# PV in fp32 on two 64-column halves of the tensor engine, with scores and QKV products on such halves

**Trace summary.** The page is one execution under the profiler, slowest core; times in us unless marked ns, Lnnn a source line. Parts: engine busy times, 40 slices in busy tenths (PEclk is TensorE's granted clock), DMA queues, the critical chain, the costliest instruction groups (busy, mean ns, idle before and its releaser), DMA issues.

```text
span 2768.6 us, 41832 instructions
## 1 busy us (share of the span) xinstructions
PE 2734.0 (99%) x14674; PEld 1401.1 (51%) x14674; DVE 1990.4 (72%) x2803; ACT 1480.9 (53%) x2174; POOL 611.0 (22%) x420
## 2 busy tenths in 40 slices
PE   6999999999999999999999999999999999999999
PEld 3444444444444444444444444447566575756656
DVE  7899888899999888888888899953535334353421
ACT  4777777777777777777777777721111112111110
POOL 2552352224323222322332220200000000000000
PEclk9999999999999999999999999999999999999999
DMA  7512311223322122222222243041120202112000
GB/s 224 97 35 68 75 30 30 49 58 69 72 57 53 35 64 69 71 69 71 76 73 73 56 128 105 24 145 58 35 79 14 92 15 78 43 50 69 23 18 18
DMA packets 257261, 177.87 MB, mean 64 GB/s; under 512 B 172585, under 2 KB 210671, under 8 KB 256409
## 3 DMA queue, kind: packets, MB, share of 16 engines
q1 hardware_dynamic: 256826, 175.85, 24.0%
q10 hardware_dynamic: 288, 0.04, 0.0%
HBM read 96.23 MB, written 40.80 MB: 49 GB/s over the span
## 4 chain that ended last, share of the span: by engine, by line
PE 94%; DVE 3%; ACT 1%; SPq 1%; DMA 1%; issue 0%; POOL 0%; DVEq 0%; ACTq 0%
PE at_ps L1852 18%; PE at_ps L1201 16%; PE at_ps L1198 16%; PE at_ps L1189 16%; PE at_ps L1878 15%; PE at_ps L1220 10%; DVE at_plo L972 1%; PE at_ps L1871 1%; PE at_ps L1814 1%; PE at_ps L1831 1%; PE at_ps L1906 0%; DMA st_wm_first<-in_L_cond_b_mod 0%; PE at_ps L216 0%; SPq L475 0%; ACT at_aff L781 0%
## 5 line engine op out<-in xcount | busy, mean ns | idle before, releaser
L972 DVE TENSOR_TENSOR at_plo<-at_p 128x1024 fp32r<-128x1024 f32 x1024 | 1236.8, 1239 | 170.6 <-ACT at_p L751 167.0
L751 ACT ACTIVATE at_p<-at_ps 128x1024 f32<-128x1024 f32 x1024 | 1038.7, 1028 | 403.8 <-PE at_ps L1189 401.7
L1201 PE MATMUL at_ps<-at_plo,at_vr 128*37 128x512 f32 x2048 | 1072.1, 591 | 0.0
L1198 PE MATMUL at_ps<-at_p,at_v 128*73 128x512 bf16 x2048 | 796.5, 389 | 1.8 <-DVE at_plo L972 1.2
L620 POOL TENSOR_TENSOR at_tssq<-at_tssq,power 128x8 f32<-128x8 f32 x112 | 278.0, 2483 | 921.1 <-DVE at_tssq L915 920.5
L1852 PE MATMUL at_ps<-ml_w2s,ml_hid 128*128 128x288 f16 x3348 | 414.9, 286 | 0.0
L1878 PE MATMUL at_ps<-ml_xhi,ml_w 128*128 128x512 f16 x1296 | 381.9, 379 | 0.0
L1852 PEld LDWEIGHTS at_ps<-ml_w2s,ml_hid 128*128 128x128 f16 x3348 | 327.5, 98 | 82.0
L1198 PEld LDWEIGHTS at_ps<-at_p,at_v 128*73 128x73 f16 x2048 | 232.6, 114 | 247.4 <-DVE at_plo L972 9.0
L1201 PEld LDWEIGHTS at_ps<-at_plo,at_vr 128*37 128x37 f32 x2048 | 233.5, 114 | 220.6
L1189 PE MATMUL at_ps<-at_qk_even 109*128 (+1 forms) x1024 | 309.2, 383 | 4.9 <-ACT at_p L751 4.6
(11 more groups left out here) (189 smaller groups left out, 2226.6 us busy)
## 6 DMA issues: line engine op xcount, KB each, us to landing
head_sums<-at_oT SPq DMA_DIRECT2D x256, 72.0 KB
ml_held<-head_sums SPq DMA_DIRECT2D x64, 256.0 KB
at_xy<-in_L_cond_w SPq DMA_DIRECT2D x34, 288.0 KB
w_halves<-at_wq SPq DMA_DIRECT2D x68, 144.0 KB
at_xy<-in_x SPq DMA_DIRECT2D x32, 288.0 KB, 2.9
ml_x<-in_x SPq DMA_DIRECT2D x8, 1152.0 KB, 5.6
out<-ml_x SPq DMA_DIRECT2D x7, 1152.0 KB, 4.5
ml_held<-head_rden SPq DMA_DIRECT2D x24, 216.0 KB
```

Source lines behind the costliest of these rows:

```text
L751: act.activation(p[:, s % NP, :], ps[:, 2 * (s % 2):2 * (s % 2) + 2, :].rearrange("p a n -> p (a n)"), ACT.Exp).then_inc(exp_done, 1)
L972: nc.vector.tensor_tensor(plo[:, s % NP, :], p[:, s % NP, :], high, ALU.subtract).then_inc(plo_ready, 1)
L1198: nc.tensor.matmul(acc[0:VW, bass.ds((U % 2) * CH, CH)], v16[:, h % 2, 2 * s + a, 0:VW], high, start=(s == 0 and a == 0), stop=False, skip ...
L1201: last = nc.tensor.matmul(acc[0:RW, bass.ds((U % 2) * CH, CH)], vr[:, h % 2, 2 * s + a, 0:RW], plo[:, s % NP, a * CH:(a + 1) * CH], start= ...
```

**Starting point.**

| | before |
|---|---|
| time, median of 3 runs | 2,771.49 us |
| span of the profiled execution | 2,768.6 us |
| PE busy | 2,734.0 us (99%) |
| DVE busy | 1,990.4 us (72%) |
| ACT busy | 1,480.9 us (53%) |
| POOL busy | 611.0 us (22%) |
| PE busy, 130 to 1,800 us | 1,666.4 of 1,670 us |
| PE busy, 1,800 to 2,768 us | 965.5 of 968 us |

**Task.**

```python
mod = swish(c) @ w_mod + b_mod
sh_msa, sc_msa, g_msa, sh_mlp, sc_mlp, g_mlp = split(mod, 6, axis=1)
xn = _ln(x) * (1 + sc_msa[:, None, :]) + sh_msa[:, None, :]
qkv = xn @ w_qkv + b_qkv
qkv = qkv.reshape(B, N, 3, NH, HD).transpose(2, 0, 3, 1, 4)
q, k, v = (qkv[0], qkv[1], qkv[2])
q = _ln(q, g_q)
k = _ln(k, g_k)
attn = softmax(einsum('bhqd,bhkd->bhqk', q, k) * HD ** (-0.5), axis=-1)
o = einsum('bhqk,bhkd->bhqd', attn, v)
o = o.transpose(0, 2, 1, 3).reshape(B, N, H) @ w_proj + b_proj
x = x + g_msa[:, None, :] * o
xn2 = _ln(x) * (1 + sc_mlp[:, None, :]) + sh_mlp[:, None, :]
h = gelu(xn2 @ w1 + b1, approximate=True)
x = x + g_mlp[:, None, :] * (h @ w2 + b2)
```

**Modification.** PV becomes one fp32 product for each key tile, on v with a column of ones (37 columns): the even key tile writes partitions 0 to 36 and the odd one 64 to 100, which are two 64-column halves of the array. The vector engine adds the two halves once for a unit. The low part of p, the copies of v on GpSimd, and the second store of the sums with its load and addition in the MLP stage are gone. Each score and QKV product is written as two with 64 columns of weights. The loops of the tensor engine's program are unrolled.

```diff
             def scores(G, U, h, qc, s):
                 for a in range(2):
-                    last = nc.tensor.matmul(ps[:, 2 * (s % 2) + a, :], qk[0:SW, GH + h, (2 * s + a) * P:(2 * s + a + 1) * P],
-                                            qk[0:SW, h, bass.ds(qc * CH, CH)], start=True, stop=True)
+                    for c in range(0, P, HP):
+                        key = (2 * s + a) * P + c
+                        last = nc.tensor.matmul(ps[c:c + HP, 2 * (s % 2) + a, :], qk[0:SW, GH + h, key:key + HP],
+                                                qk[0:SW, h, qc * CH:(qc + 1) * CH], start=True, stop=True)
                 last.then_inc(scores_ready, 1)
...
-                pe.wait_ge(plo_ready, U * STEPS + s + 1)
+                pe.wait_ge(exp_done, U * STEPS + s + 3)
+                bank = slice((U % 2) * CH, (U % 2 + 1) * CH)
                 for a in range(2):
-                    high = p[:, s % NP, a * CH:(a + 1) * CH].bitcast(BF16).rearrange("p (n t) -> p n t", t=2)[:, :, 1]
-                    nc.tensor.matmul(acc[0:VW, bass.ds((U % 2) * CH, CH)],
-                                     v16[:, h % 2, 2 * s + a, 0:VW], high,
-                                     start=(s == 0 and a == 0), stop=False, skip_group_check=True)
-                    last = nc.tensor.matmul(acc[0:RW, bass.ds((U % 2) * CH, CH)],
-                                            vr[:, h % 2, 2 * s + a, 0:RW],
-                                            plo[:, s % NP, a * CH:(a + 1) * CH],
-                                            start=False, stop=(s == STEPS - 1 and a == 1), skip_group_check=True)
+                    last = nc.tensor.matmul(acc[a * HP:a * HP + RW, bank], v32[:, (G % 2) * NT + 2 * s + a, h, :], p[:, s % NP, a * CH:(a + 1) * CH],
+                                            start=(s == 0), stop=(s == STEPS - 1))
                 last.then_inc(pv_done, 1)
...
                 for n in some:
-                    l, rhs = ops[n]
-                    last = nc.tensor.matmul(tile_bank(X, 0, 3 * GW), l, rhs[:, g * 3 * GW:(g + 1) * 3 * GW],
-                                            start=(n == 0), stop=(n == len(ops) - 1))
+                    for c, ops in zip(range(0, P, HP), halves_of):
+                        l, rhs = ops[n]
+                        last = nc.tensor.matmul(tile_bank(X, 0, 3 * GW)[c:c + HP], l, rhs[:, g * 3 * GW:(g + 1) * 3 * GW],
+                                                start=(n == 0), stop=(n == count - 1))
...
-            def keep_oT(U):
-
-                act.wait_ge(pv_done, U * STEPS + 1)
-                act.wait_ge(oT_stored, (U + 1) * OS)
-                act.copy(oT[:, :], acc[0:VW, bass.ds(((U + 1) % 2) * CH, CH)]).then_inc(oT_ready, 1)
...
+            def keep_sums(U):
+
+                bank = bass.ds(((U + 1) % 2) * CH, CH)
+                dve.wait_ge(pv_done, U * STEPS + 1)
+                dve.wait_ge(oT_ready, U - 1 + OT)
+                nc.vector.tensor_copy(half[:, :], acc[HP:HP + RW, bank]).then_inc(half_ready, 1)
+                dve.wait_ge(half_ready, U)
+                dve.wait_ge(oT_stored, (U + 1) * OS)
+                nc.vector.tensor_tensor(oT[:, :], acc[0:RW, bank], half[:, :], ALU.add).then_inc(oT_ready, 1)
...
-                    high = p[:, s % NP, :].bitcast(BF16).rearrange("p (n t) -> p n t", t=2)[:, :, 1]
-
-                    nc.vector.tensor_tensor(plo[:, s % NP, :], p[:, s % NP, :], high, ALU.subtract).then_inc(plo_ready, 1)
+                    if s == LAG and not first:
+                        keep_sums(U)
```

More of the change, by code:

```diff
@@ L7 @@
 F32 = mybir.dt.float32
-F32R = mybir.dt.float32r
 F16 = mybir.dt.float16
-BF16 = mybir.dt.bfloat16
 I32 = mybir.dt.int32
@@ L33 @@
 QK = 2 * GH
-VW = 2 * HD + 1
-VP = VW + 1
 RW = HD + 1
-RP = RW + 1
+HP = P // 2
 SW = 3 * HD + 1
@@ L48 @@
 OT = 2
-OS = 3 * 16
+OS = 2 * 16
 def bcast(ap, axis, n):
@@ L79, in __init__ @@
         self.wm_mid = sb("wm_mid", [P, 4 * H], F32, 117504)
-        self.wm_tail = sb("wm_tail", [P, 4 * H], F32, 126720)
+        self.wm_tail = sb("wm_tail", [P, 4 * H], F32, 127232)
         self.rows = (sb("rows_first", [P, KC * P], F32, 103168), sb("rows_rest", [P, KC * P], F32, 207104))
@@ L83, in __init__ @@
         self.b2_rows = sb("b2_rows", [P, H], F32, 164096)
[L84 to L89, removed]
+        self.sT = sb("sT", [P, KC, 32], F32, 157440)
+        self.cT, self.eT, self.rT = (sb(n, [P, KC, B], F32, 158080 + 64 * i) for i, n in enumerate(("cT", "eT", "rT")))
+        self.gain2 = sb("gain2", [P, 2, HD], F32, 158272)
+        self.bound = sb("bound", [P, 2], F32, 158592)
+        self.mean = [sb(f"mean{g}", [P, self.SLICED * 8], F32, 158656 + 192 * g) for g in range(self.AHEAD)]
+        self.stage = [sb(f"stage{g}", [P, self.SLICED, self.COLS], F32, (127232, 192256)[g]) for g in range(self.AHEAD)]
         self.tails, self.bias_hi = xhi[:, 0, N - CH:N - CH + self.COLS], xhi[:, 1, N - CH:N - CH + self.COLS]
-        later = self.later = [sb(f"later{g}", [P, QK, N // 2], F32, at) for g, at in ((2, 126720), (3, 75520))]
+        later = self.later = [sb(f"later{g}", [P, QK, N // 2], F32, at) for g, at in ((2, 127232), (3, 75520))]
         self.word = [[t[:, i, N // 4:N // 4 + self.COLS] for i in range(self.SLICED)] for t in later]
@@ L373, in attention_mlp @@
         qk_even = sb("qk_even", [P, QK, N], F16, 75520)
[L374 to L380, removed]
+        v32 = sb("v32", [P, 2 * NT, GH, RW], F32, 108288)
+        qk_odd = sb("qk_odd", [P, QK, N], F16, 127232)
+        stk = sb("stk", [P, 2, TPC, QK, P], F16, 127232)
+        sq = sb("sq", [P, TPC, 2 * GW], F32, 143616)
+        xc = sb("xc", [P, 2, TPC, QK, HD], F32, 148224)
+        p = sb("p", [P, NP, 2 * CH], F32, 160000)
         xin = sb("xin", [P, 2 * TPC, H], F32, 159488)
@@ L383, in attention_mlp @@
         aff = sb("aff", [P, 2, CH], F32, 188160)
-        v16 = sb("v16", [P, 2, NT, VP], F16, 192256)
-        vr = sb("vr", [P, 2, NT, RP], F32R, 196992)
-        oT = sb("oT", [VW, CH], F32, 201856)
+        half = sb("half", [RW, CH], F32, 196992)
+        oT = sb("oT", [RW, CH], F32, 201856)
         tstk = sb("tstk", [P, QK, P], F16, 203904)
@@ L399, in attention_mlp @@
         nstats = stats[:, 0, :, :]
-        pgate = keep.gate[:, 16:20]
         qkT = (qk_even, qk_odd)
@@ L419, in attention_mlp @@
         tq_stored = [sem(f"tq_stored{n}") for n in range(len(STORED))]
-        scores_ready, exp_done, plo_ready, pv_done = sem("scores"), sem("exp"), sem("plo"), sem("pv")
-        oT_ready, oT_stored = sem("oT"), sem("oT_stored")
+        scores_ready, exp_done, pv_done = sem("scores"), sem("exp"), sem("pv")
+        half_ready, oT_ready, oT_stored = sem("half"), sem("oT"), sem("oT_stored")
         t_mm, t_sq, t_ssq, t_msq, t_rstd, t_yn, t_yg, t_high, t_low, t_stored = (
@@ L435, in attention_mlp @@
                   [(w2[f * P:(f + 1) * P, :], halves.w2, f * P, slice(0, H)) for f in range(FT)])
-        vh_ready, head_ready, first_head = sem("vh"), sem("head"), sem("first_head")
         g_scores, g_max, g_diag, g_row, g_done = sem("g_scores"), sem("g_max"), sem("g_diag"), sem("g_row"), sem("g_done")
-        ends = Ends(t_mm, t_yn, t_stored, scores_ready, head_ready, pv_done, exp_done, oT_ready, oT_stored)
+        ends = Ends(t_mm, t_yn, t_stored, scores_ready, pv_done, exp_done, oT_ready, oT_stored)
         start = Start(nc, ctx, keep, place, ps, wq, xhi, x, c, w_mod, b_mod, w_qkv, b_qkv, g_q, g_k, b2, gates_dram)
@@ L505, in store_sums @@
                 sp.wait_ge(oT_stored, OS * (U + OT))
-                for part, p0 in ((0, 0), (1, RW)):
-                    sp.dma_start(sums_dram[part, bass.ds(C, 1), bass.ds(h * HD, HD), :].rearrange("c d t -> (c d) t"),
-                                 oT[p0:p0 + HD, :]).then_inc(oT_stored, 16)
+                sp.dma_start(sums_dram[bass.ds(C, 1), bass.ds(h * HD, HD), :].rearrange("c d t -> (c d) t"),
+                             oT[0:HD, :]).then_inc(oT_stored, 16)
                 sp.dma_start(den_dram[bass.ds(C, 1), bass.ds(h, 1), :].rearrange("c h t -> (c h) t"),
@@ L588, in _ @@
         def _(pool):
[L589 to L613, removed]
             def tile_power(X):
@@ L657, in _ @@
             power(0)
-            pool.wait_ge(start.low, 2)
-            pool.memset(v16[:, :, :, HD:HD + 1], 1.0)
-            pool.memset(vr[:, :, :, HD:HD + 1].bitcast(F32), 1.0).then_inc(start.ones_ready, 1)
             rstd_of(3)
@@ L666, in _ @@
                 pool.memset(stk[:, a, :, :, SW:P], 0.0).then_inc(start.stk_ready, 1)
+            pool.memset(v32[:, :, :, HD:RW], 1.0).then_inc(start.ones_ready, 1)
             power(1)
-            head_of(0, 0, NT // 2)
             for m in range(2, len(PARTS)):
@@ L671, in _ @@
             tile_power(0)
-            head_of(1, NT // 2, NT)
             for U in range(GROUPS * UNITS):
@@ L691, in _ @@
                     rest.gpsimd_early(pool, u)
-                if u % NCH == 2 and U // NCH + 1 < B * NH:
```

(104 more changed lines are left out.)

2 lines of the change are left out of this document (1 added, 1 removed).

**Forecast.** The prediction took tensor-engine time as the bound, with 94% of the chain on that engine. From 2,771 us it took 40 for PV and 10 for scores and QKV: about 2,720 us, 8 in 10 between 2,670 and 2,772.

**Outcome.** New time over old: 0.9744, so faster.

| | before | after |
|---|---|---|
| time, median of 4 runs | 2,771.0 us | 2,700.29 us |
| span of the profiled execution | 2,768.6 us | 2,698.4 us |
| PE busy | 2,734.0 us | 2,666.8 us (99%) |
| DVE busy | 1,990.4 us | 952.9 us (35%) |
| ACT busy | 1,480.9 us | 1,430.3 us (53%) |

The ratio is 0.9744, with a 95% interval of 0.9731 to 0.9758: 71 us faster. By the last row the stretch of the PV products went from 1,699.7 to 1,629.7 us, so all 70 us of the span's gain lie in attention; the start and the MLP stage gave nothing.

What follows compares the result with a forecast made beforehand.

Steps and rivals of the forecast that it cites:

- Fp32 at half the array costs no more than the two products it replaces: PV in attention: two fp32 products, each on its own 64 columns, replace four; 0.91 to about 0.87 us a step.
- the engine ran at half its later rate: Two-part fp32 products at the start: 432-column products came 0.36 us apart, later 0.18 us, so 4.05 us was scaled.
- Fp16 halves run together: Scores and QKV in attention: fp16 products spread over two halves keep their columns and were counted as equal in time.
- the strongest way to the other side: Fp16 halves don't overlap: scores cost 460 us more, QKV 289 us more, ending near 3,470 us; slower overall given 0.14.
- Scores and QKV win about 10 us because halves share the small gap behind a product: Scores and QKV in attention: the small gap after each product is shared by two halves, winning some 10 us.
- PV's term: PV products in attention: about 0.91 to 0.87 us a step, 40 us over 1,024 steps.
- the two terms: The forecast's gains in attention: 40 us from PV and some 10 us from scores and QKV.
- Taking the low part off the vector engine is worth nothing by itself: Vector engine's 1.24 us a step for the low part of p is off the path; dropping it alone gives nothing.
- never without work: Tensor engine from 130 us to 1,800 us: claimed to have work at all times, so only its time counts.
- All halves of one shape, so that the array need not change shape: PV, scores and QKV: all halves have one shape, so the array need not change between lines; no size given.

**Why the prediction was right, and what it had wrong.**

The prediction gave 2,720 us, 2,670 to 2,772, and faster with a chance of 0.76; measured were 2,700.29 us, from 2,771.0.

**The main cause.** The change swaps products that took longer than their columns for products that don't, at the same count of columns. A step went from about 1.36 us to 1.29 us, with 1.28 us of columns in both, and 1,024 steps of 70 ns are the 71 us. Before, bf16 products that read every second place of p and fp32r products made up PV. With nothing changed in the kernel before but the bf16 products' streamed operand, now fp16 columns lying side by side, it took 2,754.2 us, 16 less. With the fp32r products replaced by such fp16 products as well, and the subtraction that fed them gone, it took 2,698.8 us, the time of the kernel after, with no halves and no fp32 in its attention. The subtraction gone alone, with the fp32r products kept, took 2,764.6 us, 5.5 less. So about 16 us lay in the bf16 operand read at every second place, about 50 in fp32r, and about 5 in short waits that went with the subtraction, each to a few us. Why an fp32r product takes some 24 ns more than its columns no run shows, nor whether the bf16 operand's step or its type counts. The prediction had the fp32 pair's time right, but not this reason: it did not ask why four products of 0.23 us took more than their columns.

**Fp32 at half the array costs no more than the two products it replaces: right.** The prediction read from fp32 products on 32-column parts at the start that the parts work side by side, and sized PV at 0.87 us a step after 0.91 us. It is 0.86 us. With both key tiles on one half the kernel took 3,577.5 us, 0.857 us more a step, so a lone fp32 product takes that long and the pair on two halves takes no longer. One reading on the way is not shown: that the engine ran at half its later rate during the two-part products of the start was taken from other products, some 12 us later, while the profile gives a granted clock of 1.00 from 17.5 to 21.6 us. It is not needed. In the kernel after, two parts took 3.10 us for 1,728 columns each, as long as four parts took for as many at 65 us in the kernel before (3.12 us):

```profile
23.22 3.10 PE L212 MATMUL at_ps<-st_wm_first,st_sT 128*32 128x512 f32 x24 [1.90 <-DMA st_wm_first<-in_L_cond_b_mod]
```

The Trainium skill's page "TensorEngine Tiling (Array Packing)", under Theoretical Speedup, gives up to 2 times for a dimension of at most 64; the trace agrees, with 1.71 us on one half against 0.86 us on two.

**Fp16 halves run together: right.** No row of before showed it, and the strongest way to the other side, near 3,470 us, was that they don't. Four score products of 64 columns take 0.43 us after, as two whole ones do in the kernel without fp32r.

**Scores and QKV win about 10 us because halves share the small gap behind a product: the step that failed.** The reason was wrong: whole fp16 products without fp32r around them, no halves at all, also took 0.43 us for the scores of a step. The gap was not behind every product; it stood at the bf16 and fp32r products and at the score behind them. The size depends on where the border between PV and scores is drawn. In the chain, the scores of a step fell from 0.45 to 0.43 us where they don't follow QKV, in about 800 of 1,024 steps, some 16 us, and QKV gave about 2 us (0.01 us in each of 224 halves of tiles), 18 in place of 10. By the distance between starts over all of attention, the median of the scores fell from 0.443 to 0.434 us only, some 7 us, and QKV gave 3: that is the forecast size, for another reason. PV's term, 40 us, was 50 in the chain, and some 60 by the starts (0.92 to 0.86 us). Together the two terms were put at 50 us and came to about 70: that is the 20 us between forecast and result.

**Taking the low part off the vector engine is worth nothing by itself: nearly right, but only before the change.** In the kernel before it was worth 5.5 us: the tensor engine was not quite "never without work", but idle for 3.6 us from 130 to 1,800 us. But put back into the kernel after, the subtraction brings it to 2,826.5 us, slower than before the change: a unit became short (12.9 us) and took in 3.9 us of other vector work, so eight subtractions of 1.22 us no longer fit. Dropping the low part gives little, and without dropping it the change loses.

**All halves of one shape, so that the array need not change shape: right, and it was worth far more than the prediction let on.** It put no price on it. With PV alone on halves and scores and QKV whole, the kernel took 2,927.6 us, 227 us more than after, or 111 ns for each of two borders a step, and 157 us more than before. Scores run no faster on halves than whole (0.43 us a step either way), but writing scores and QKV as halves too is what makes the change a gain. The Trainium skill's page "TensorEngine Tiling (Array Packing)", under Key Properties, says that changing the tiling mode, not just the tile, drains the engine; the trace agrees, with scores at 0.54 us behind PV on halves and 0.43 us behind products of their own shape.

**The program written out: no step was put on it, and it has none.** Alone in the kernel before it took 2,771.1 us.

**What to carry to other kernels.**

Where the chain runs on the tensor engine, hold each product's share of the chain against its columns at the granted clock: 12 ns too much in each of 6,144 products was 71 us here, and swapping one kind of product at a time told where it sat. If a part of the work goes onto halves of the array, take all that is interleaved with it onto halves of the same shape. And when the critical engine gets faster, add up the next engine's work against the new period, as work that was free before may no longer fit.

**What the hardware showed that was not expected.**

- A change between whole and half products costs about 111 ns (227 us over 2,048 changes), whereas 73-column bf16 and 37-column fp32r products alternate without one (1.36 us a step, alternating or grouped).
- An fp32r product with 512 columns takes some 24 ns more than a 16-bit one (50 us over 2,048 products, the score behind it counted in), and a product with a bf16 operand read at every second place some 8 ns more than one with an fp16 operand lying side by side (16.3 us over 2,048).
- 128 columns of weights in place of 73 made the kernel 12.6 us slower, 7 ns a product, though the streamed columns were the same.
